# Order of a chunk's loads in the layer-0 expert loop, and the buffer of its denominator sum

### What does this kernel compute?

```python
def _bi_wkv(r, k, v, w, u, time_emb):
    ...
    _, (nf, df) = lax.scan(step, init, (ekv_t, ek_t))
    _, (nb, db) = lax.scan(step, init, (ekv_t, ek_t), reverse=True)
    ...
    num = nf + nb - ekv + euk * vf
    den = df + db - ek + euk
    base = jax.nn.sigmoid(r.astype(jnp.float32)) * (num / jnp.maximum(den, 1e-08))
    out = base * (0.8 + 0.2 * tf)
...
x = x + _L0_ffn_ref(_L0_cond_ref(x, fside, fside, L0_cond_w, L0_cond_u, cond_512), ...)
x = x + _L1_ffn_ref(_L1_cond_ref(x, fside, fside, L1_cond_w, L1_cond_u, cond_512), ...)
```

### What does the change do?

SyncE issues chunk `i` in the odd tile of pair `i`, in front of the weights of tiles `t+4` and `t+3`, where it issued chunk `i-1` in the even tile of pair `i`. It waits no longer for `c_dm` (VectorE has read the denominator). So that the load can overwrite `df` then, GpSimd sums the denominator in `db`, and VectorE reads it there.

```diff
             def load_chunk(q):
 
                 sp.wait_ge(c_num, q)
-                sp.wait_ge(c_dm, q)
                 for n, src in (("kT", fs_t), ("ek", ek_d), ("df", ekv_d), ("e21", eu_d)):
                     sp.dma_start(cD[n][:, :], src[q]).then_inc(c_in, 16)
...
                 i, p = divmod(t, 2)
                 if p == 0 and 0 <= i - 3 < NQ:
                     store_ratio(i - 3)
-                if p == 0 and 1 <= i - 1 < NQ:
-                    load_chunk(i - 1)
+                if p == 1 and 1 <= i < NQ:
+                    load_chunk(i)
                 if t + 4 < NGD:
                     load_gu(t + 4, p)
                 if t + 3 < NGD:
...
                         pl.wait_ge(c_db, i)
-                        g.tensor_tensor(cD["df"][:, :], cD["df"][:, :], cD["db"][:, :], ALU.add).then_inc(c_s2, 1)
+                        g.tensor_tensor(cD["db"][:, :], cD["df"][:, :], cD["db"][:, :], ALU.add).then_inc(c_s2, 1)
                         pl.wait_ge(c_dd, i)
                         pl.wait_ge(c_s2, i)
-                        g.tensor_tensor(cD["df"][:, :], cD["df"][:, :], cD["dd"][:, :], ALU.add).then_inc(c_den, 1)
+                        g.tensor_tensor(cD["db"][:, :], cD["db"][:, :], cD["dd"][:, :], ALU.add).then_inc(c_den, 1)
...
-                v.tensor_scalar(INV[:, :], cD["df"][:, :], 1e-8, None, ALU.max).then_inc(c_dm, 1)
+                v.tensor_scalar(INV[:, :], cD["db"][:, :], 1e-8, None, ALU.max).then_inc(c_dm, 1)
```

### Where does the old version spend its time?

How to read it: one execution, slowest core, us unless ns; L and a number is a source line. 1 busy time by engine, 2 the same in 40 slices (tenths; PEclk the granted TensorE clock), 3 DMA queues, 4 the chain that set the end, 5 groups by cost and what they waited for, 6 DMA issues and landing times.

```text
span 1432.4 us, 21124 instructions
## 1 busy us (share of the span) xinstructions
PE 1260.9 (88%) x6014; PEld 1015.3 (71%) x6014; DVE 659.8 (46%) x1267; ACT 573.2 (40%) x1099; POOL 775.2 (54%) x491
## 2 busy tenths in 40 slices
PE   3899289898989979559999999998999999999874
PEld 1455178787867768338998998886877878788763
DVE  4999747787698795272122112122231221312240
ACT  5664433434434454432233223344343443433431
POOL 6897636665675553154335435646656475564632
PEclk9999589999999999879999999999999999999998
DMA  7465524655736776853123413525444253352432
GB/s 265 164 218 177 171 54 122 199 150 159 210 96 204 220 221 156 240 180 100 64 88 104 118 59 117 134 89 148 132 134 119 91 151 125 116 135 88 117 97 38
DMA packets 73463, 199.51 MB, mean 139 GB/s; under 512 B 11536, under 2 KB 19728, under 8 KB 62032
## 3 DMA queue, kind: packets, MB, share of 16 engines
q1 hardware_dynamic: 55664, 156.44, 31.7%
q0 software_dynamic: 17696, 41.75, 14.8%
HBM read 248.88 MB, written 51.00 MB: 209 GB/s over the span
## 4 chain that ended last, share of the span: by engine, by line
PE 50%; POOL 15%; issue 13%; DMA 9%; DVE 7%; ACT 2%; DVEq 2%; POOLq 1%; SPq 1%; ACTq 0%
PE bank L1249 22%; PE bank L1324 21%; DMA out<-yo,idx 4%; DMA D_e<-eu_d 4%; PE bank L1044 3%; POOL D_df L688 2%; POOL A_ek L581 2%; POOL A_e L588 2%; PE bank L1169 1%; POOL wcl L722 1%; POOL A_ekv L585 1%; POOL out L661 1%; POOL A_t L598 1%; POOL D_e L693 1%; PE bank L1172 1%
## 5 line engine op out<-in xcount | busy, mean ns | idle before, releaser
L722 POOL TENSOR_TENSOR wcl<-wrw,wch 128x1024 fp32r<-128x1024 f32 x124 | 311.3, 2526 | 320.0 <-ACT wch L968 319.8
L1779 DVE SCALAR_TENSOR_TENSOR htl<-bank,hth 128x512 fp32r<-128x512 f32 (+1 forms) x256 | 130.8, 553 | 505.9 <-ACT hth L1001 505.9
L1001 ACT ACTIVATE hth<-bank 128x512 fp32r<-128x512 f32 (+1 forms) x256 | 111.7, 489 | 439.5 <-PE bank L1249 422.8
L1249 PE MATMUL bank<-XTh,wch 128*128 128x384 f32 (+2 forms) x640 | 229.0, 358 | 20.1 <-POOL wcl L722 14.0
L1249 PE MATMUL bank<-XTh,wcl 128*128 128x384 f32 (+2 forms) x640 | 224.4, 351 | 0.0
L1249 PE MATMUL bank<-XTl,wch 128*128 128x384 f32 (+2 forms) x640 | 224.1, 350 | 0.0
L1324 PE MATMUL bank<-wch,hth 128*128 128x512 f32 x488 | 192.2, 394 | 8.5 <-DVE bank L1811 4.6
L1324 PE MATMUL bank<-wch,htl 128*128 128x512 f32 x488 | 191.2, 392 | 0.0
L1324 PE MATMUL bank<-wcl,hth 128*128 128x512 f32 x488 | 190.9, 391 | 0.0
L1249 PEld LDWEIGHTS bank<-XTh,wch 128*128 128x128 f32 x640 | 122.8, 192 | 39.7 <-issue 26.0
L968 ACT ACTIVATE wch<-wrw 128x1024 fp32r<-128x1024 f32 x126 | 134.0, 1063 | 0.0
(11 more groups left out here) (253 smaller groups left out, 2133.1 us busy)
## 6 DMA issues: line engine op xcount, KB each, us to landing
rgu<-gu SPq DMA_DIRECT2D x78, 1024.0 KB
wrw<-wc SPq DMA_DIRECT2D x64, 1024.0 KB, 5.0
rdn<-dn SPq DMA_DIRECT2D x39, 1024.0 KB
A_kT<-fs_t SPq DMA_DIRECT2D x16, 256.0 KB, 3.2
sgT<-x_t SPq DMA_DIRECT2D x4, 1024.0 KB, 8.0
ek_d<-A_ek SPq DMA_DIRECT2D x16, 256.0 KB, 2.2
ekv_d<-A_ekv SPq DMA_DIRECT2D x16, 256.0 KB, 2.0
eu_d<-A_e SPq DMA_DIRECT2D x16, 256.0 KB, 2.4
```

Of the source, the lines that this page charges most:

```text
L722: g.tensor_tensor(half_of(wcl, p), half_of(wrw, p), half_of(wch, p).bitcast(F32), ALU.subtract)\
L1001: s.activation(hth[p][:, c:c + n], banks[h][:, 0:n], ACT.Relu).then_inc(f_hh, 1)
L1249: last = m.matmul(bank_[:, 0:n], w1c(w, wp)[:, k, sub * P:(sub + 1) * P], a[:, xp, k, c:c + n], start=(k == 0 and i == 0), stop=(k == KD - ...
L1779: v.scalar_tensor_tensor(htl[p][:, c:c + n], banks[h][:, 0:n], 0.0, hth[p][:, c:c + n].bitcast(F32), ALU.max, ALU.subtract).then_inc(f_hl, 1)
```

### How fast was the old version?

| what | before |
|---|---|
| median of 3 runs | 1437.4 us |
| profiled execution, its own time | 1434.64 us |
| its span | 1432.4 us |
| PE busy | 1260.9 us (88%) |
| VectorE (DVE) busy | 659.8 us (46%) |
| GpSimd (POOL) busy | 775.2 us (54%) |
| ScalarE (ACT) busy | 573.2 us (40%) |
| mean granted TensorE clock | 0.951 |
| chain that ended last, share of D_e<-eu_d (the last load of a chunk) | 4% |

### Faster or slower?

New time over old: 1.0315, so slower.

The changed kernel took 1481.73 us (median of 4 runs, 1481.07 to 1484.94) beside 1436.57 us before on the same chip: ratio 1.0315, 95% interval 1.0267 to 1.0363, so 45.2 us slower. The predicted direction held; the time lies 15.7 us above the top of the range.

A forecast was written before the change was run, and what follows sets the result against it. PE bounds the layer-0 loop, with VectorE's chunk waits reaching it. +12.6 us and +3 to +8 us, less a little for later slack, sum near +16 us over 1437.4: predicted 1452 us, range 1436 to 1466.

The forecast's parts named there:

- The chunk does not start sooner, because num ends last.: SyncE's chunk load also waits for num, which ended last (382.93; first load 382.96), so dropping the bound's wait frees nothing.
- The store falls behind, and holds the ratio in front of the scans.: In SyncE's queue the ratio store falls behind chunk and weights; scans, behind VectorE's ratio, start near 397.7 instead of 393.5.
- Three pairs with a new expert in the odd tile, 4.2 us each, +12.6 us.: Pairs where a new expert's 2 MB were issued ahead of the chunk: scans about 4.2 us later, three pairs, +12.6 us.
- In the other pairs 1.7 us more on VectorE, of which 0.3 to 0.7 reach PE, +3 to +8 us.: Some 11 other pairs, store behind the chunk: estimated 1.7 us more on VectorE, 0.3 to 0.7 reaching PE, +3 to +8 us.
- If the small store does not queue behind the loads, 1425 us.: Strongest other side: three waits of about 4.3 us go, nothing replaces them, about 1425 us; no chance of its own given.

### Why the prediction had the direction right and the size wrong

The main cause of the 45 us is that SyncE issues all these transfers in program order, and the chunk's load, moved up, waits there for num, GpSimd's sum of the chunk before (211.9 us in the changed kernel, 10.2 before); the ratio store and the new experts' weights, which used to go ahead, went behind it. It is the order alone: with the other buffer and without the dropped wait, but with all loads and stores in the old order, the kernel took 1437.7 us, as before (1437.2 us).

Both parts are shown, the store and the weights, but they overlap and do not add up. With the store alone put back in front of the chunk the kernel took 1459.2 us instead of 1481.7: 22.5 us came back. In that kernel the usual pairs of tiles, those without a new expert, are as short as before (157.9 us for eight, 158.4 before). The other 22 us (1459.2 - 1437.2) lie in the pairs with a new expert, where ScalarE stood up to 7.8 us for gate-up weights. With the gate-up weights alone put back in front the kernel took 1465.03 us, 29.4 us more than the kernel before on that chip (1435.65 us). With both in front it took 1456.08 us, still 20.4 us more: there the weights stood behind the store's own wait and left 4.9 us after VectorE's ga (the gated rows) instead of 1.2, and VectorE then stood up to 8.4 us for the chunk behind them.

Point by point:

- "The chunk does not start sooner, because num ends last." Right. The first load still goes when num ends (310.97 against 310.94).
- "The store falls behind, and holds the ratio in front of the scans." Right. VectorE's ratio overwrites the buffer that the store reads, so it waits for the store, and the scans stand behind it in VectorE's order. The ratio's waits for the store rose from 0.6 us in 2 places to 75.2 us in 14, and the scans' waits for the chunk fell from 22.9 to 0.5 us. The Trainium skill, "DMA: Bandwidth & Descriptors", section "Queues, rings and completion order", says that each DMA engine consumes descriptors in ring order, though completion is not first-in first-out for an issuing engine; the changed kernel's trace agrees with the first half in that the store, behind 3 MB of loads, released its reader 14.97 us after the first of those loads was issued.
- "Three pairs with a new expert in the odd tile, 4.2 us each, +12.6 us." Near in size, 16.0 us (89.8 - 73.8), with the scans 5.0 us later on average, but with half of the cause, so the nearness is partly luck: the prediction said that the weights fall behind and gave that no price. With the store back in front the scans of these pairs started 3.5 us earlier than before the change, and still the pairs stayed at 92.0 us. With the gate-up weights back in front and the store still behind they fell to 77.8. The two delays overlap in these pairs, so removing the store's alone gains nothing there.
- "In the other pairs 1.7 us more on VectorE, of which 0.3 to 0.7 reach PE, +3 to +8 us." This is the step that failed. The eight usual pairs cost 19.4 us (177.8 - 158.4) and the three with a new expert in the even tile 12.3 us (84.9 - 72.6), together 31.7. In a usual pair the scans started 2.6 us later on average, counted from the pair's start (15.7 against 13.0), and the pair grew by 2.4 us (19.4 / 8): nearly all of VectorE's delay came through. The 1.7 us were estimated from no row; the delay was larger, since SyncE takes 5.2 us from the first chunk load to the store. It was not hidden, because hardly a wait of VectorE stood behind it: in one usual pair of the changed kernel VectorE ran from the scans to the next ga (322.01 to 328.57 us) without one. In that pair PE, busy for all of its 18.5 us before, was idle for 2.8 of its 22.2 us. With the ratio's wait for the store taken out, the scans started at 13.0 us again and the eight pairs took 158.9 us.
- "If the small store does not queue behind the loads, 1425 us." It did fall behind them: with only chunk and store swapped in the old order the kernel took 1457.6 us, and the ratio stood 48.0 us for the store.

The down weights add some of the rest: with the store back in front ScalarE still waited 7.3 us for them in 3 places, all in the three pairs with a new expert in the even tile, and these pairs stayed 7.3 us longer than before (79.9 - 72.6). That share was not isolated. Part of the loss shows as longer matmuls, 16.1 us more PE busy at a mean granted clock of 0.938 (0.951 before); what the clock alone costs was not separated either.

### What carries over to other kernels?

Moving a load up in the program of an issuing engine moves its wait up too: ask when that wait ends, and list everything behind it that could have gone meanwhile. A small store that frees a buffer may have to go in front of loads, if another engine soon needs the buffer: behind one chunk's loads alone it cost 20 us here. But its own wait then holds up what stands behind it. Count a delay on an engine as hidden only if the engine has a wait behind the delayed place that can shrink. Its busy share does not tell: in one usual pair VectorE was busy only 14.9 of 18.5 us before the change, and the pair still grew by 3.7 us (22.2 - 18.5) when its scans came 4.2 us later.

### What did the runs show of the hardware that was not expected?

Issue code that moves nothing still takes time: in a usual pair SyncE needed 3.9 us from the last chunk load to the store (312.31 to 316.18), though the pair has no new expert, so that neither of the weight loads in between had anything to move. And a store of 256 KB took long to release its reader: 5.2 us after its issue in that pair, and 6.65 us in the kernel with only chunk and store swapped, where it stood right behind 1 MB of loads.
